# Self-attention row maxima: three of sixteen first-pass units copied to SBUF in half precision by ScalarE and folded there by VectorE

## The diff under test

In pairs from the second on, the first-pass units number 1, 6 and 11 (of 16) are no longer reduced by VectorE from PSUM. ScalarE copies the unit, after the exponential of the same step, into one of four half-precision buffers in SBUF, which frees the PSUM slot. Three steps later VectorE folds the copy from 512 to 256 columns a head, takes its own unit of that step, and folds again to 128; another step later it reduces the 128 columns a head to the maximum. AIDED has 44 units. VectorE has its usual unit in every step but those of the 44.

```diff
+AIDED = [(b, p, u) for b in range(B) for p in range(HP) for u in (1, 6, 11)
+         if PER * (b * HP + p) + u >= PER + 5]
+AID_LAG = 4
...
+def aid_row(b, p, u):
+
+    return PER * (b * HP + p) + u - PER - 5
...
+AID_AT = {aid_row(*unit): unit for unit in AIDED}
...
+        aid_area = [v.bitcast(F16).rearrange("p (k j n) -> p k j n", k=2, j=2)
+                    for v in (wm[:, 5120:6144], stage[:].rearrange("p k n -> p (k n)"))]
...
+        def aid_place(b, p, u):
+
+            return aid_area[b * HP + p >= 6][:, AIDED.index((b, p, u)) % 2]
...
                         act.activation(pr[0:nk, n % RP, :], src[0:nk, :], ACT.Exp, scale=SCALE).then_inc(free(("s", a, b, i)), 1)
+                        if kind == "self" and b * PER * HP + i in AID_AT:
+                            unit = AID_AT[b * PER * HP + i]
+                            n = AIDED.index(unit)
+                            if unit[0] * HP + unit[1] == 6:
+                                act.wait_ge(sem("sp_m1"), at("sp_m1", "all"))
+                            if n >= 2:
+                                act.wait_ge(sem("aided"), at("aided", a, *AIDED[n - 2]))
+                            src = filled(act, ("p1", a, *unit))
+                            act.activation(aid_place(*unit), src.rearrange("p (j n) -> p j n", j=2), ACT.Identity
+                                           ).then_inc(free(("p1", a, *unit)), 1)
...
                     if kind == "self" and u == len(units) - 1:
+                        if (b, p, 11) in AIDED:
+                            dve.wait_ge(sem("aided"), at("aided", a, b, p, 11))
...
+                def aided(b, p, u):
+
+                    t, n = units[u]
+                    dve.wait_ge(sem("fold"), at("fold", a, b, p, u, 1))
+                    dve.tensor_reduce(mhalves[:, p % 2, n, :, t:t + 1], aid_place(b, p, u)[:, :, 0:P], AX.X, ALU.max, negate=True
+                                      ).then_inc(sem("aided"), mark("aided", a, b, p, u))
+
+                def folded(b, p, u, h):
+
+                    buf, n = aid_place(b, p, u), (256, 128)[h]
+                    if h:
+                        dve.wait_ge(sem("fold"), at("fold", a, b, p, u, 0))
+                    else:
+                        emptied(dve, ("p1", a, b, p, u))
+                    dve.tensor_tensor(buf[:, :, 0:n], buf[:, :, 0:n], buf[:, :, n:2 * n], ALU.max
+                                      ).then_inc(sem("fold"), mark("fold", a, b, p, u, h))
...
+                        elif t[1] == "s1" and t[0] == "p1" and t[2:] in AIDED:
+                            continue
                         else:
                             maxima(*t[1:]) if t[0] == "p1" else turned_out(*t[1:])
...
                 for i, (p, qh, kt) in enumerate(steps):
+                    if kind == "self" and b * PER * HP + i - AID_LAG in AID_AT:
+                        aided(*AID_AT[b * PER * HP + i - AID_LAG])
+                    if kind == "self" and b * PER * HP + i - AID_LAG + 1 in AID_AT:
+                        folded(*AID_AT[b * PER * HP + i - AID_LAG + 1], 0)
                     side(ahead[i])
+                    if kind == "self" and b * PER * HP + i - AID_LAG + 1 in AID_AT:
+                        folded(*AID_AT[b * PER * HP + i - AID_LAG + 1], 1)
```

## What the kernel has to compute

```python
def _L1_xcond_ref(x, c, context, W_mod, ...):
    B, N, H = x.shape
    NH = 16
    hd = H // NH
    scale = hd ** (-0.5)
    ...
    attn_w = jax.nn.softmax(jnp.einsum('bhqd,bhkd->bhqk', q, k) * scale, axis=-1)
    attn_out = jnp.einsum('bhqk,bhkd->bhqd', attn_w, v)
    ...
```

## Baseline

| | before |
|---|---|
| median of 3 runs | 1769.5 us (1765.52 to 1771.32) |
| the profiled execution | 1768.31 us, span 1766.5 us |
| VectorE busy over the span | 1232.0 us (70%) |
| ScalarE busy over the span | 746.7 us (42%) |
| TensorE busy over the span | 1322.1 us (75%) |
| row maxima of the self-attention (L1650) | 256 reductions, the first at 217.5 us, the last at 641.8 us |
| exponentials from 246 to 645 us (L1343) | 238, 236.9 us busy |

### Profiler output for the unedited kernel

One profiled execution on the slowest core, in us unless ns is written; L12 is line 12 of the kernel. 1 busy time (PEld: TensorE's weight loads), 2 busy tenths in 40 slices (PEclk: granted clock), 3 DMA queues, 4 the chain that ended last, 5 costly groups with the idle time before them and its releaser, 6 DMA issues. The chain is left out here.

```text
span 1766.5 us, 25633 instructions
## 1 busy us (share of the span) xinstructions
PE 1322.1 (75%) x9073; PEld 694.9 (39%) x9073; DVE 1232.0 (70%) x3112; ACT 746.7 (42%) x1108; POOL 521.5 (30%) x389
## 2 busy tenths in 40 slices
PE   2586978888787886678875755354658997899996
PEld 2433531122121122325554534232434647555565
DVE  8567578888888865665537485999987784334443
ACT  0242216766656782245423232666652222234431
POOL 6353117000104002632306532666664501000000
PEclk9766868999999997759995767575658998899998
DMA  5413421021210011410033433021004100100000
GB/s 183 123 43 68 123 37 58 22 58 25 33 15 9 22 37 32 107 25 31 1 98 71 130 51 85 1 51 31 10 16 135 54 1 13 31 1 13 13 13 12
DMA packets 58414, 83.07 MB, mean 47 GB/s; under 512 B 18653, under 2 KB 29154, under 8 KB 58032
## 3 DMA queue, kind: packets, MB, share of 16 engines
q1 hardware_dynamic: 43504, 55.53, 12.5%
q10 hardware_dynamic: 11232, 14.37, 4.4%
q0 software_dynamic: 3552, 11.54, 2.2%
HBM read 52.05 MB, written 17.25 MB: 39 GB/s over the span
## 5 line engine op out<-in xcount | busy, mean ns | idle before, releaser
L1343 ACT ACTIVATE area<-psum 128x1024 f32<-128x1024 f32 (+1 forms) x352 | 349.5, 1022 | 363.8 <-PE psum L828 301.4
L1650 DVE TENSOR_REDUCE mhalves<-psum 128x2 f16<-128x1024 f32 x256 | 308.5, 1224 | 54.5 <-PE psum L769 46.9
L858 PE MATMUL psum<-area,vs 128*32 128x512 f32 (+1 forms) x1408 | 228.9, 730 | 1.8 <-ACT area L1332 1.0
L828 PE MATMUL psum<-qs,ks 49*128 49x512 f16 (+1 forms) x640 | 140.1, 440 | 58.6 <-DMA qs<-mt 20.0
L2082 POOL TENSOR_SCALAR vare<-mv 128x8 f32<-128x8 f32 x16 | 4.5, 281 | 544.6 <-DVE mv L1594 544.5
L769 PE MATMUL psum<-ks,qs 49*128 49x512 f16 x512 | 102.5, 401 | 54.9 <-ACT area L1343 46.5
L618 PE MATMUL psum<-ht,wm 128*128 128x512 f16 x576 | 131.7, 391 | 14.2 <-ACT area L1374 8.2
L816 PE MATMUL psum<-identf,vs 128*77 128x128 f32 x256 | 57.6, 398 | 96.1 <-POOL vs L2165 80.6
L1652 DVE TENSOR_REDUCE m<-psum 128x8 f16<-128x616 f32 (+1 forms) x96 | 88.4, 933 | 57.3 <-PE psum L777 56.6
L828 PEld LDWEIGHTS psum<-qs,ks 49*128 49x128 f16 (+1 forms) x640 | 33.2, 103 | 232.6 <-issue 101.6
L618 PE MATMUL psum<-wm,area 128*128 128x256 f16 (+1 forms) x880 | 106.0, 281 | 5.6 <-DVE area L1981 2.4
(11 more groups left out here) (240 smaller groups left out, 2419.7 us busy)
## 6 DMA issues: line engine op xcount, KB each, us to landing
scratch<-area SPq DMA_DIRECT2D x22, 512.0 KB, 4.1
ht<-onorm SPq DMA_DIRECT2D x288, 32.0 KB, 2.0
qs<-scratch ACTq DMA_DIRECT2D x63, 128.0 KB, 4.8
qs<-scratch SPq DMA_DIRECT2D x57, 128.0 KB, 4.1
ks<-scratch ACTq DMA_DIRECT2D x27, 128.0 KB, 7.4
scratch<-xn SPq DMA_DIRECT2D x6, 512.0 KB, 3.1
stage<-in_L_xcond_w_m_dram POOLq DMA_DIRECT2D x12, 256.0 KB, 3.2
stage<-in_L_xcond_e_w_dram POOLq DMA_DIRECT2D x12, 256.0 KB, 3.0
```

Of the source, the lines that this page charges most:

```text
L828: mm = pe.matmul(sl[k][0:nk, j * 512:(j + 1) * 512], ks[lo:lo + HALF, 2 * p + j, at_:at_ + nk], qs[lo:lo + HALF, p, qh * 512:(qh + 1) * 51 ...
L858: mm = pe.matmul(o[32 * c:32 * c + 32, :], vs[0:nk, vt, 2 * p + j, :], e[qh][0:nk, j, :], start=(kt == 0), stop=(kind != "self" or kt == T ...
L1343: act.activation(pr[0:nk, n % RP, :], src[0:nk, :], ACT.Exp, scale=SCALE).then_inc(free(("s", a, b, i)), 1)
L1650: dve.tensor_reduce(mhalves[:, p % 2, n, :, t:t + 1], src, AX.X, ALU.max, negate=True).then_inc(free(("p1", a, b, p, u)), 1)
```

## On the chip

Slower: a run takes 0.94% more time than it did.

| | before | after |
|---|---|---|
| median of 6 runs each | 1766.47 us (1755.94 to 1771.32) | 1781.75 us (1780.41 to 1789.27) |
| ratio of the times | | 1.0094, 95% interval 1.0071 to 1.0118 |
| the profiled execution's span | 1766.5 us | 1780.4 us |
| the last pair's maxima are complete (L1658, L1690) at | 643.14 us | 657.09 us |

The kernel became about 15 us slower. In the two profiled executions the whole difference, 13.9 us, stands before the last pair's maxima are complete: 657.09 - 643.14 = 13.95 us.

The account below looks back on a forecast made before the run. The prediction took VectorE as fullest, with three PSUM slots tying the engines and the latest setting each step. Copy and fold delays of 0 to 2 us a pair, times 14.7 pairs, likeliest 11 us, gave 1780 us, range 1758 to 1798.

Parts of the forecast that it names:

- a ring of three slots: Self-attention: VectorE, ScalarE and TensorE share three PSUM slots, so the latest of them sets a step of about 1.68 us.
- 11 us more: The likeliest total loss in self-attention, from 0 to 2 us a pair times 14.7 pairs, 0 to 29 us.
- double pace: Half-precision folds on VectorE take 0.42 and 0.29 us; with the 0.42 us reduction, 1.14 us a unit.
- the single pace: Slower case for VectorE's folds: 1.04 ns a column, 1.54 us a unit with the reduction, so VectorE loses 14 us.
- the fullest engine: In the self-attention run VectorE is busy 43.8 of 50 us, beside TensorE with 42.1 and ScalarE with 33.8.
- its 4 us: VectorE's gain if folds run at double pace: 0.09 us a unit over the 44 units.
- the other side: Faster case, chance 0.27: early-freed slots and double-pace folds recover VectorE's 4 us and part of 46 us waiting, near 1758 us.
- plain steps: Self-attention steps without a guest piece, where ScalarE's copy was to cost about 0.5 us by delaying a first-pass unit.
- a guest piece: Steps where ScalarE also has other work put in; there the copy was to cost 0.7 us.
- heavy steps: Where VectorE's heavy steps follow the copy, it was to gain about 0.5 us.
- the unit after next: The first-pass unit needing the second exponential's slot, to come 1.02 us later because the copy stands between two exponentials.
- 0.2 to 0.5 us each: Lengthening of the steps where VectorE's folds land, as their slack was 0.3 us at most.

## Review

### Why the prediction was right, and where it was not

The main cause: VectorE's reductions hardly set the pace of this stage, and what the change put in their place stood in the loop that did. A run formed the 44 units as before, but folded or reduced only two of them and copied only four. VectorE's busy time fell by 47 us, and the kernel took 1760.0 us beside 1762.8 us, a ratio of 0.9986 with an interval of 0.9962 to 1.0009. The most that the change could have won was thus some 7 us, and probably less. In the traces, two steps of this kernel and of the kernel before take the same 2.89 us, with one or with two reductions in them: TensorE's scores, ScalarE's exponential, the next first-pass unit that waits for the slot, the values product. The copy stands in this loop.

From the level of that run, "neither", each part was measured alone. The last two columns are from the one profiled execution of each kernel. The stage is the time between the operations that combine the maxima of the first pair and of the last, and one pair is the fifth of its 15 intervals, from about 358 to 385 us, in which no fold was held up by GpSimd. The 16 combining operations of the kernel before and of the kernel after (duration in ns: shortest, median, longest; first and last start):

```profile
L1658 DVE TENSOR_TENSOR m<-mhalves x16: 166/167/1915, 246.5 to 643.1; 128x16 f16<-128x16 f16 x16
```

```profile
L1690 DVE TENSOR_TENSOR m<-mhalves x16: 166/168/169, 244.7 to 657.1; 128x16 f16<-128x16 f16 x16
```

| what was done to the 44 units | ratio to before | over "neither" | stage, us | one pair, us |
|---|---|---|---|---|
| the kernel before | | | 396.6 | 26.41 |
| neither copied nor folded | 0.9986 | | 393.1 | 26.00 |
| 1.06 us of ScalarE each, no slot held | 1.0033 | +0.47%, 8 us | 398.8 | 26.82 |
| copied, not folded | 1.0074 | +0.88%, 15.5 us | 407.0 | 27.24 |
| folded, not copied | 1.0055 | +0.69%, 12 us | 405.4 | 26.20 |
| folded, not copied, two units' folds left out | 1.0041 | +0.55%, 10 us | 397.3 | 26.20 |
| copied and folded: the change | 1.0094 | +1.08%, 19 us | 412.4 | 27.24 |

All rows but the first keep the folds of the first two units, one of which GpSimd's first update of x held up for 3.47 to 3.86 us, so the differences over "neither" do not contain this. Against the kernel before it is a small part of the loss: the first two intervals took 60.3 us in the changed kernel, 59.0 us with neither, and 57.3 us before.

The two parts do not add up: 15.5 + 12 us is more than 19 us. In the pair shown, folds cost 0.20 us alone and nothing on top of the copies, which fits parts that delay the same loop at the same time. For the folds alone, 9.2 us of the stage are one pair, in which GpSimd's update of x held up a fold for 4.07 us: it took 34.98 us, and 25.75 us with the folds of two units left out.

- *The sign, the time and the range.* The prediction was 1780 us, between 1758 and 1798, most likely slower. Measured were 1781.75 us, 15 us more than before. The mechanism named, a ring of three slots that ties the engines so that VectorE idles where its unit is gone, is what the traces show: an idle 1.24 us before the reduction at 418.81 us, and 44.1 us of waiting from 300 to 640 us in place of 30.6 us. The nearness of the time is in part luck. The forecast of 11 us more started from 1769.5 us, the median of three executions; six gave 1766.5 us. And the 11 us are not the sum of the terms given for copies and folds, as the points on them show.
- *The pieces of VectorE's work.* An estimated 1.14 us for two folds at double pace and a short reduction against 1.22 us. Measured where nothing held them up: 0.415 + 0.279 + 0.427 = 1.12 us. Between 256 and 512 columns a fold grows by (0.415 - 0.279) / 256 = 0.53 ns a column, half of the 1.04 ns of the single pace. The Trainium skill's page "VectorE: DVE Perf Modes", section "What auto-detection actually checks", says that an operation with two sources reaches a mode of double pace if every tensor is 16-bit with unit step; the trace agrees. Over all 44 units the pieces took 1.24 us each on the mean, for GpSimd held up some of the folds, which the prediction had not reckoned with.
- *What VectorE's gain was worth.* The prediction took VectorE to be the fullest engine and let its 4 us count at least on the other side, towards 1758 us. Its busy time fell by 6.6 us, and the kernel took longer; even 47 us less bought nothing that the medians show. A full engine is not always the one that paces: in the two steps told above the loop of 2.89 us runs from TensorE to ScalarE and back, and two reductions of 2.58 us fit beside it.
- *The copy, mis-sized.* It was put at 0.5 us in plain steps, 0.7 us with a guest piece, and minus 0.5 us ahead of heavy steps, without saying how many there are of each. One of each would be 0.7 us a pair, 10 us in all. Copies alone cost 15.5 us over 44 units, 0.35 us each on the mean, and 1.24 us for the three of the pair in the table. No gain ahead of VectorE's heavy steps is there to be seen in the total.
- *Which slot waits.* The prediction had the unit after next wait for the second exponential. In a place read from the trace of the changed kernel, the very next unit waited for the copied unit's own slot: the copy ran from 417.30 to 418.32 us, and TensorE formed the unit at 418.38 us, because the transpose of the maxima had taken one slot of the ring and shifted the order. When ScalarE got as much time but held no slot, the cost was 8 us and not 15.5 us; so the holding of the slot is, roughly, the other half of what copies cost.
- *The folds, mis-sized.* With 0.2 to 0.5 us each and three a pair they would be 9 to 22 us; with 10 us for the copies this makes 19 to 32 us, not the 0 to 29 us with 11 us as the likeliest that the prediction went by. On top of the copies they cost 1.0094 - 1.0074, about 3.5 us; alone, 10 to 12 us. The errors in copy and folds are of opposite sign, which is another part of why 1780 us was so near.

What stays open is why folds alone cost some 10 us in a loop that a missing reduction hardly shortens. The profiled executions say where the cost lies: with two units' folds left out, the stage is 4.3 us longer than with neither, 4.8 us in the last nine intervals and nothing in the first six. On top of the copies the folds cost 5.3 us, 5.1 us of it in the last nine. That they lengthen steps in which VectorE also serves a normalization was only argued, and the pair in the table, which has such pieces too, does not bear it out. When the folds of units 1 and 6 were moved to emptier steps, the time did not change (a ratio of 1.0098 against 1.0094), but one pair met GpSimd there, and the other 14 intervals took 6.4 us less in the profiled execution. What the collision near 560 us costs in the medians stays open as well: with folds of one or two columns it was still there and the ratio was 1.0044, and with those folds left out it was 1.0041.

### What to carry to other kernels

Before work is moved off the fullest engine, leave that work out altogether and time the rest: here that one run says that 44 reductions less, 47 us of busy time, are worth 7 us at most, and the cost of whatever takes them over comes off that. Where engines share a ring of slots, read the loop from one use of a slot to the next, and count a helper's operation at its full length if it stands in that loop. An idle engine may be idle because it is needed at a certain moment; here 44 copies of 1.02 us on ScalarE, which was busy for 42% of the span, cost some 15 us.

### What the runs showed of the hardware

An operation of VectorE with two inputs in SBUF lasted until a GpSimd operation that ran at the time was over: 4.07 us in place of 0.28 us for 128 columns a head, and 4.20 us for a single column, beside a GpSimd addition over x of 4.5 us. The kernel before has it too. Its timelines show GpSimd's first update of x and the combining of two halves of the maxima, 0.17 us in the median:

```profile
270.00 4.53 POOL L2109 TENSOR_TENSOR x<-x,gbias 128x2048 f32<-128x2048 f32 x1
```

```profile
272.63 1.92 DVE L1658 TENSOR_TENSOR m<-mhalves 128x16 f16<-128x16 f16 x1
```

It ended at 274.55 us, GpSimd's at 274.53 us. In the kernel after a fold met that first update in its stead, at 269.83 us, for 3.48 us. The Trainium skill's page "SBUF — State Buffer", section "SBUF: two separate sides", says that VectorE and GpSimd share a pair of ports as an exclusive lock, which a VectorE operation with two SBUF inputs contends for against a GpSimd operation that reads SBUF; the traces agree. The reductions from PSUM were not held up: in the kernel before all 256 lasted between 1.19 and 1.234 us. So each fold is a new chance to meet GpSimd, and a small shift of the schedule decides: the update near 560 us was missed by the changed kernel, and struck with the copies cut down, with the two struck folds also made narrow, and with the folds moved. One such hit left TensorE busy for 4.1 of 10 us, and in the 10 us behind it the granted clock was 0.53.
